# Scan kernel: two of 32 state products per group moved to TensorE transposes and ScalarE scaling

## The chip, the cores and the metric

One Trainium2 chip, all 8 cores, each working alone on 2 of the 16 batches. The time is the device time of the slowest core in microseconds (us), the median of several runs. The engines of a core are TensorE (PE; its weight loads are PEld), VectorE (DVE), ScalarE (ACT), GpSimd (POOL) and SyncE (SP), which issues the DMAs.

## What is computed

The input has 16 batches of 64 x 64 positions with 256 channels. A first layer multiplies each position by a gate found from a softmax. The second layer is a state-space block, applied to 64 sequences of 64 steps in each batch, and nearly all of the time goes into it:

```python
xz = jnp.einsum('btc,ec->bte', xr, W_in)
xc, z = jnp.split(xz, 2, axis=-1)          # 512 inner channels each
xc = silu(conv of 4 taps over xc)
x_dbl = jnp.einsum('btd,ed->bte', xc, W_xproj)   # dt_in (16), B (16), C (16)
dt = jax.nn.softplus(jnp.einsum('btr,dr->btd', dt_in, W_dt) + b_dt)
dA = jnp.exp(jnp.einsum('btd,ds->btds', dt, A))
dBu = jnp.einsum('btd,bts->btds', dt * xc, Bm)
h = dA_t * h + dBu_t                        # 16 states for each channel
y = jnp.einsum('bds,bs->bd', h, C_t)
y = (y + xc * D_skip) * silu(z)
out = rms_norm(y @ W_out) * ln_w + res
```

## The kernel before

**Groups and pairs.** A batch of 4096 tokens is worked in 8 groups of 512 tokens (8 sequences), so a core runs 16 groups. The 512 inner channels lie in 4 tiles of 128 partitions. A unit of the recurrence is one of the 16 states for one channel tile, and two channel tiles of one state make a pair: 32 pairs in a group, numbered w = 0 to 31; 0 to 15 belong to the first two channel tiles (the first half), 16 to 31 to the other two.

**What a pair goes through.** ScalarE writes the decay `exp(dt*A)` into PSUM (`hbank`, two places that take turns, L1253: two instructions of 128x512). GpSimd writes the drive `u*B` (L1345, up to three ahead). VectorE scans both into the state: in two halves in place in PSUM (L1560) where nothing else is to be done between, otherwise in one instruction of 128x1024 (L1587). Then the state is multiplied by the row C, which a DMA has spread over all partitions. For 21 pairs VectorE does this (L1567 and L1569 by halves, L1595 in one); for the 11 pairs in `POOL_PAIRS` the scan writes into the SBUF buffer `prod` and GpSimd multiplies there (L1334). `prod` has 4 slots. TensorE turns each product by eight 128x128 transposes that add up in PSUM (`ybank`, L871, `add_states`), so that y comes out with tokens on the partitions.

**Order.** Every engine runs one list of instructions in order, and they meet by semaphores only. Within pair w each engine has two half steps, v = 2w and 2w+1, in which the projections of the next group and the output of the last one are placed by tables of v (`CONV_PE`, `OUT_PE`, `OUT_ACT` and so on) or w (`OUT_DVE`, `GATE_DVE`). ScalarE's exps for pair w wait for the product (or, for a pair of GpSimd, the scan) of pair w-2, which had the same place in `hbank`. TensorE adds a product of VectorE in the pair after it (`sums`), and one of GpSimd right after the following one of VectorE; at w = 15 and 31 it adds all that is left. At w = 16 VectorE scans and then gates y with silu(z) (`gate`, L1518): for that all 16 products of the half must have been added. The gated y is turned back by TensorE (L851), copied by ScalarE (L1236, in pair 17) and the skip term is added (L864).

**The work of the other groups.** Output tiles of the group before: TensorE at v = 8, 18, 28, 38 (L819, L823), ScalarE's square, logarithm and exp at v = 10, 20, 30, 40 (L1212 to L1223), VectorE in pairs 5, 10, 15, 21 (L1501 between scan and product, L1507 after it). Convolution taps at v = 10, 20, 30, 40 and the three half steps after (L763); the two other projections at v = 6, 16, 26, 36 (L755) and 14, 24, 34, 46 (L792). The first group of a batch has no output to do and the last one no projection; in the last group of the first batch all engines already prepare the next batch. A group ahead of which nothing ran (two of them) has a prologue in which xc, dt and z are made one after the other (L673 to L709).

Of the kernel before, what the change touches and what calls it, by code (L numbers as in the profile page):

```python
# [34 lines left out]
P = 128  # L35
# [29 lines left out]
Z_PE = (14, 24, 34, 46)  # L65
XD_PE = 48
# [5 lines left out]
RT_ACT = (46, 60)  # L72
# [39 lines left out]
POOL_PAIRS = (1, 4, 7, 10, 12, 14, 17, 20, 23, 26, 29)  # L112
NP = len(POOL_PAIRS)
ND = PAIRS - NP
# [6 lines left out]

def dve_prods(w):

    if w < 0:
        return dve_prods(w + PAIRS) - ND
    return sum(not by_pool(u) for u in range(w))
# [9 lines left out]
def summed_through(w):  # L136

    return w + 1 + by_pool(w)
# [46 lines left out]
def build(nc, x, w123, b123, win_t, conv_w, conv_b, wxp, wdt_t, b_dt, a_log, d_skip, wout_t, ln_w,  # L185
# [7 lines left out]
    with ctx:  # L193
# [102 lines left out]
        gt4 = sb("gt4", [P, 5, TILES])  # L296
        ssq = sb("ssq", [P, GTILES])
        lms = sb("lms", [P, GTILES])
        rms = sb("rms", [P, GTILES])
        sqj = sb("sqj", [P, C])  # L300
# [92 lines left out]
        s_pp = sem("pool_prod_ready")  # L393
        s_sum = sem("sum_done")
# [11 lines left out]
        def row_there(eng, loaded, n, w):  # L406

            eng.wait_ge(loaded[w % 4], n * (16 * PAIRS // 4) + (16 * (w // 4) + 16))

# [20 lines left out]
        def _(sp):  # L430
# [148 lines left out]
        def _(pe):  # L579
# [106 lines left out]
            def prologue(n, q):  # L686
# [16 lines left out]
                pe.wait_ge(s_xdd, n + 1)  # L703
                for i in range(DK):
                    nc.tensor.matmul(psum[:, 1 + i, :], wdt[:, i * P:(i + 1) * P], xd, start=True,
                                     stop=True).then_inc(s_dtf, 1)
                for i in range(DK):
# [3 lines left out]
                    mm.then_inc(s_zf, 1)  # L711
                    if i == 2:

                        pe.wait_ge(s_dt, n * DK + 1)
                        pe.wait_ge(s_u, n * DK + 1)
# [4 lines left out]
                                                    + [(DT_PE[i], ("dt", i)) for i in (1, 3)])]  # L720

            def second_bank_free(who, n, outp):
# [13 lines left out]
                elif kind == "z":  # L736
                    pe.wait_ge(s_zd, n * DK + (i + 1))
                else:
# [3 lines left out]
            def project(v, n, q, outp):  # L742
# [25 lines left out]
                if XD_PE <= v < XD_PE + DK:  # L768
# [6 lines left out]
                    if k == DK - 1:  # L775
                        mm.then_inc(s_xdf, 1)
                for i in steps(DT_PE, v):
# [156 lines left out]
        def _(act):  # L934
# [166 lines left out]
            def prologue(n, q):  # L1101
# [29 lines left out]

            def project(v, n, q, first):

                for i in steps(CONV_ACT, v):
# [102 lines left out]
            def step(n, q, g, first, proj, outp, following):  # L1238

                for w in range(PAIRS):  # L1240
# [6 lines left out]
                    if by_pool(w - 2):  # L1247
# [68 lines left out]
        def _(pool):  # L1316
# [12 lines left out]
            def multiply_by_c(n, w):  # L1329

                row_there(pool, s_c, n, w)
# [42 lines left out]
        def _(dve):  # L1374
# [148 lines left out]
            def step(n, q, prev, proj, following):  # L1523
# [28 lines left out]
                def pair_in_halves(w):  # L1552
# [11 lines left out]
                    row_there(dve, s_c, n, w)  # L1564
# [7 lines left out]
                for w in range(PAIRS):  # L1572
                    half, s = divmod(w, NS)

                    if not by_pool(w) and not something_between(w):
# [10 lines left out]
                    state = prod[:, w % SLOTS, :, :] if by_pool(w) else decay  # L1586
# [3 lines left out]
                    if not by_pool(w):  # L1590

                        row_there(dve, s_c, n, w)
# [121 lines left out]
```

## Time and profile before

| | us |
|---|---|
| median of 3 runs (2172.87 to 2175.56) | 2174.3 |
| the profiled execution, its own time | 2175.38 |
| its span, slowest core (8 cores: 2162.0 to 2173.6) | 2173.6 |
| VectorE busy | 2023.1 (93%) |
| GpSimd busy | 1642.9 (76%) |
| ScalarE busy | 1511.1 (70%) |
| TensorE busy, matmuls | 1441.6 (66%) |
| mean granted TensorE clock, slowest core | 0.851 |

The busy shares are means over the whole span, which has two stretches of the first layer in which mostly VectorE and ScalarE work. A row of the timeline gives an instruction's start and its length up to its last write; the next instruction of the engine usually starts somewhat before that end, so the pace of an engine is read from start to start. For TensorE one 128x512 product of fp32 data shows as two matmul records, a transpose as one.

### The profile page before, as it was taken

How to read it: one execution, taken by the hardware profiler on the slowest of the kernel's cores; microseconds unless marked ns; L12 is line 12 of the kernel's file. 1: busy time of each engine (PE TensorE's matmuls, PEld its weight loads, DVE VectorE, ACT ScalarE, POOL GpSimd, SP SyncE).
4: the chain of work that ended last, by engine and by line, in shares of the span. 5: the costliest groups of instructions: out<-in, count | busy, mean ns of one | idle time of the engine just before them, and what ended most of it. 6: DMA issues, size and time to landing. Idle time of an engine off the chain costs nothing.

```text
span 2173.6 us, 22161 instructions; the slowest of 8 cores (2162.0 to 2173.6 us)
## 1 busy us (share of the span) xinstructions
PE 1441.6 (66%) x7092; PEld 996.1 (46%) x7092; DVE 2023.1 (93%) x1893; ACT 1511.1 (70%) x2243; POOL 1642.9 (76%) x756
## 2 busy tenths in 40 slices
PE   5000677978787878786660028778878787978755
PEld 2000345656555555555540024555555565656554
DVE  3699699999999999999889977999999999999997
ACT  3697367676767676768759927676777767676843
POOL 0000499999999999998930036999999999999995
PEclk9555799999898999898885569989999999999878
DMA  5100154555555555558740004555656666565653
GB/s 138 59 0 0 23 177 162 163 168 168 173 164 166 166 176 163 172 168 191 190 127 10 0 0 135 167 157 161 177 157 174 174 164 179 161 173 165 175 159 95
DMA packets 171166, 298.49 MB, mean 137 GB/s; under 512 B 20248, under 2 KB 38168, under 8 KB 170024
## 3 DMA queue, kind: packets, MB, share of 16 engines
q1 hardware_dynamic: 171048, 297.07, 47.0%
q8 instruction: 56, 0.92, 0.2%
q14 instruction: 62, 0.51, 0.1%
HBM read 287.46 MB, written 9.54 MB: 137 GB/s over the span
## 4 chain that ended last, share of the span: by engine, by line
DVE 38%; issue 23%; POOL 16%; ACT 10%; PE 8%; DMA 3%; SPq 1%; DVEq 0%; POOLq 0%; ACTq 0%
POOL drive L1345 10%; DVE psum L1560 8%; DVE psum L1587 7%; ACT arena L1079 6%; DVE arena L1424 6%; DVE prod L1587 6%; DVE prod L1569 4%; POOL prod L1334 4%; DVE prod L1595 3%; PE psum L871 2%; POOL xT L1362 2%; PE psum L621 1%; DMA arena<-bc_rows 1%; DVE prod L1567 1%; ACT arena L1091 1%
## 5 line engine op out<-in xcount | busy, mean ns | idle before, releaser
L1345 POOL TENSOR_TENSOR drive<-arena 128x1024 f32<-128x1024 f32 x512 | 1197.1, 2367 | 30.8 <-DMA arena<-bc_rows 22.3
L1253 ACT ACTIVATE psum<-arena,amat 128x512 f32<-128x512 f32 x1024 | 667.5, 685 | 337.7 <-DVE prod L1569 228.0
L871 PE MATMUL psum<-ident,prod 128*128 128x128 f32 x4096 | 572.9, 295 | 308.4 <-DVE prod L1569 190.6
L871 PEld LDWEIGHTS psum<-ident,prod 128*128 128x128 f32 x4096 | 502.0, 153 | 467.5 <-DVE prod L1569 296.2
L1560 DVE TENSOR_TENSOR_SCAN psum<-psum,drive 128x512 f32<-128x512 f32 x464 | 540.9, 1212 | 10.2 <-POOL drive L1345 6.9
L1334 POOL TENSOR_TENSOR prod<-prod,arena 128x1024 f32<-128x1024 f32 x176 | 415.3, 2360 | 34.9 <-DVE prod L1587 32.5
L1587 DVE TENSOR_TENSOR_SCAN prod<-psum,drive 128x1024 f32<-128x1024 f32 x176 | 401.7, 2282 | 4.9 <-ACT psum L1253 3.9
L1362 POOL TENSOR_TENSOR xT<-xT,arena 128x512 f32<-128x512 f32 x32 | 39.3, 1271 | 378.3 <-DVE arena L1459 378.3
L1424 DVE CUSTOM_DVE_ANT_0 arena<-arena 128x4096 f32<-128x4096 f32 x64 | 280.8, 4423 | 14.6 <-ACT arena L1079 13.0
L1079 ACT ACTIVATE arena<-arena,nm,x1c 128x4096 f32<-128x4096 f32 x64 | 243.1, 3799 | 11.9 <-DVE num L1424 11.8
L1587 DVE TENSOR_TENSOR_SCAN psum<-psum,drive 128x1024 f32<-128x1024 f32 x104 | 237.8, 2286 | 11.6 <-ACT psum L1253 11.2
L652 PE MATMUL psum<-ident,gt 128*128 128x128 f32 x128 | 19.8, 325 | 295.3 <-DVE gt L1453 293.1
L763 PE MATMUL psum<-raw,cdiag 128*128 128x512 f32 x448 | 215.4, 608 | 0.0
L1567 DVE TENSOR_TENSOR prod<-psum,arena 128x512 f32<-128x512 f32 x232 | 156.8, 676 | 1.0 <-DMA arena<-bc_rows 1.0
L1569 DVE TENSOR_TENSOR prod<-psum,arena 128x512 f32<-128x512 f32 x232 | 157.6, 680 | 0.0
L652 PEld LDWEIGHTS psum<-ident,gt 128*128 128x128 f32 x128 | 18.8, 236 | 296.2 <-issue 151.8
L1595 DVE TENSOR_TENSOR prod<-psum,arena 128x1024 f32<-128x1024 f32 x104 | 126.7, 1218 | 0.3
L763 PEld LDWEIGHTS psum<-raw,cdiag 128*128 128x128 f32 x448 | 80.3, 197 | 64.4 <-issue 64.4
L792 PE MATMUL psum<-win,arena 128*128 128x512 f32 x224 | 106.6, 598 | 2.1 <-DVE osb L1507 2.1
L819 PE MATMUL psum<-wout,arena 128*128 128x256 f32 x448 | 107.4, 383 | 0.0
L755 PE MATMUL psum<-arena,win 128*128 128x512 f32 x224 | 105.6, 594 | 0.0
L819 PEld LDWEIGHTS psum<-wout,arena 128*128 128x128 f32 x448 | 85.0, 194 | 26.3 <-issue 14.0
(151 smaller groups left out, 1631.6 us busy)
## 6 DMA issues: line engine op xcount, KB each, us to landing
arena<-bc_rows SPq DMA_DIRECT2D x1024, 256.0 KB, 3.9
arena<-x SPq DMA_DIRECT2D x32, 256.0 KB, 8.9
arena<-x_rows SPq DMA_DIRECT2D x8, 1024.0 KB, 8.4
out<-osb SPq DMA_DIRECT2D x32, 256.0 KB, 4.0
win<-win_t SPq DMA_DIRECT2D x1, 1024.0 KB, 11.9
bc_rows<-arena SPq DMA_DIRECT2D x16, 64.0 KB, 3.0
wout<-wout_t SPq DMA_DIRECT2D x1, 512.0 KB, 4.7
wx<-wxp SPq DMA_DIRECT2D x1, 256.0 KB, 8.7
```

Of the source, the lines that this page charges most:

```text
L763: mm = nc.tensor.matmul(seq(pbank[:, 0, :]), cdiag[:, i, tap, :], raw[:, i, :, tap:tap + T], start=(tap == 0), stop=(tap == TAPS - 1))
L819: nc.tensor.matmul(bank[:, 0:C], yg[:, yg_slot(q, k), i * P:(i + 1) * P], wout[:, k, :], start=(k == 0), stop=(k == DK - 1))
L871: last = nc.tensor.matmul(ybank[:, kk, m * P:(m + 1) * P], prod[:, w % SLOTS, kk, m * P:(m + 1) * P], ident[:], start=False, stop=(w % NS ...
L1079: nc.scalar.activation(ee[:, i % 2, :], x0b, ACT.Exp, bias=nm[:, 2, i:i + 1], scale=x1c[:, i:i + 1], accum_out=den[:, i:i + 1]).then_inc(s ...
L1253: nc.scalar.activation(hbank[:, w % 2, kk, :], dt_sb[:, q, k, :], ACT.Exp, scale=amat[:, k, s:s + 1]).then_inc(s_da, 1)
L1334: nc.gpsimd.tensor_tensor(pair, pair, c_sb[:, w % 4:w % 4 + 1, :].to_broadcast([P, 2, GT]), ALU.mult).then_inc(s_pp, 1)
L1345: nc.gpsimd.tensor_tensor(drive[:, (n * PAIRS + w) % DRIVES, :, :], u_sb[:, q, 2 * half:2 * half + 2, :], b_sb[:, w % 4:w % 4 + 1, :].to_b ...
L1424: nc.vector.tensor_tensor_reduce(out=ee[:, i % 2, :], in0=ee[:, i % 2, :], in1=x2b, scale=1.0, scalar=0.0, op0=ALU.mult, op1=ALU.add, accu ...
L1560: nc.vector.tensor_tensor_scan(slot[:, kk, :], slot[:, kk, :], drive[:, (n * PAIRS + w) % DRIVES, kk, :], 0.0, ALU.mult, ALU.add).then_inc ...
L1569: nc.vector.tensor_tensor(prod[:, w % SLOTS, 1, :], slot[:, 1, :], c_sb[:, w % 4, :], ALU.mult).then_inc(s_pr, 1)
L1587: nc.vector.tensor_tensor_scan(wide(state), wide(decay), wide(drive[:, (n * PAIRS + w) % DRIVES, :, :]), 0.0, ALU.mult, ALU.add).then_inc( ...
L1595: nc.vector.tensor_tensor(prod[:, w % SLOTS, :, :], decay, c_sb[:, w % 4:w % 4 + 1, :].to_broadcast([P, 2, GT]), ALU.mult).then_inc(s_pr, 1)
```

## The change

The 32 products of a group are shared out anew. Pairs 9 and 14 become turned pairs (`TURNED_PAIRS`); GpSimd's pairs 10, 12 and 14 are replaced by 11 and 13, so it has 10; VectorE has 20 (it loses 9, 11 and 13 and gains 10 and 12).

A turned pair is scanned in one instruction into `prod`, as a pair of GpSimd is. TensorE then transposes the eight blocks into the pair's own place in `hbank`, in pair w+1 between its two half steps (`turn_states`). There the tokens lie on the partitions, and C is one number for each partition, so ScalarE scales with it as a pointer: four copies of 128x256 back into `prod` (`turned_times_c`), ahead of its exps for pair w+2, which need that place. TensorE adds the scaled states to `ybank` by two fp32 products of 128x512 with the identity (`add_turned_states`), as the last addition after the next product of VectorE. C by columns is made once in a group: four small transposes of `xd` and one copy (`c_columns`). A turned pair needs no row of C, so two of 64 row loads fall away. To make room `sqj` is dropped, and the squares go into `osb`. `RT_ACT` moves one 128x512 activation from v = 46 to 48.

```diff
+CT_PE = 54
+CT_ACT = 54
...
-RT_ACT = (46, 60)
+RT_ACT = (48, 60)
...
-POOL_PAIRS = (1, 4, 7, 10, 12, 14, 17, 20, 23, 26, 29)
+POOL_PAIRS = (1, 4, 7, 11, 13, 17, 20, 23, 26, 29)
+TURNED_PAIRS = (9, 14)
...
-ND = PAIRS - NP
+NTU = len(TURNED_PAIRS)
+ND = PAIRS - NP - NTU
...
+def by_vector(w):
+    return not by_pool(w) and not turned_pair(w)
...
-    return w + 1 + by_pool(w)
+    return w + 1 + (not by_vector(w))
...
+        c_cols = sb("c_cols", [P, 2, GTILES, NS])
...
-        sqj = sb("sqj", [P, C])
...
             def c_row(n, q, w):
-                if by_pool(w - 4):
-                    sp.wait_ge(s_pp, n * NP + (pool_prods(w - 3) + POOL_CREDIT))
+                if turned_pair(w):
+                    return
+                u = w - 4
+                while turned_pair(u):
+                    u -= 4
+                if by_pool(u):
+                    sp.wait_ge(s_pp, n * NP + (pool_prods(u + 1) + POOL_CREDIT))
                 else:
-                    sp.wait_ge(s_pr, n * ND + (dve_prods(w - 3) + PROD_CREDIT))
+                    sp.wait_ge(s_pr, n * ND + (dve_prods(u + 1) + PROD_CREDIT))
                 bcast(c_sb, w, q, 1, s_c)
...
                 pe.wait_ge(s_xdd, n + 1)
+                c_columns(psum[:, 0, :])
                 for i in range(DK):
...
+                    if i == 1:
+                        pe.wait_ge(s_ct, n + 1)
                     if i == 2:
...
-                                                    + [(DT_PE[i], ("dt", i)) for i in (1, 3)])]
+                                                    + [(DT_PE[i], ("dt", i)) for i in (1, 3)]
+                                                    + [(CT_PE, ("ct", 0))])]
...
+                    second_bank_free(("ct", 0), n, outp)
+                    c_columns(pbank[:, 1, :])
                 for i in steps(DT_PE, v):
                     pe.wait_ge(s_xdd, n + 1)
...
+            def turn_states(n, w):
+                pe.wait_ge(s_h, n * PAIRS + (w + 1 + H_CREDIT))
+                for m in range(GTILES):
+                    for kk in range(2):
+                        last = nc.tensor.transpose(wide(hbank[:, w % 2, :, :])[:, (2 * m + kk) * P:(2 * m + kk + 1) * P],
+                                                   prod[:, w % SLOTS, kk, m * P:(m + 1) * P], ident[:])
+                last.then_inc(s_tu, 1)
+            def add_turned_states(n, w):
+                pe.wait_ge(s_ts, GTILES * (n * NTU + turned_pairs(w + 1)))
+                states = wide(prod[:, w % SLOTS, :, :]).rearrange("p (m k e) -> p k m e", m=GTILES, k=2)
+                for kk in range(2):
+                    last = nc.tensor.matmul(ybank[:, kk, :].rearrange("p (m e) -> p m e", m=GTILES), ident[:],
+                                            states[:, kk, :, :], start=False, stop=(w % NS == NS - 1),
+                                            skip_group_check=True)
+                last.then_inc(s_sum, 1)
             def sums(n, w):
-                if not by_pool(w):
+                if by_vector(w):
                     pe.wait_ge(s_pr, n * ND + (dve_prods(w + 1) + PROD_CREDIT))
                     add_states(n, w)
-                    if w % NS and by_pool(w - 1):
+                    for u in (w - 2, w - 1):
+                        if w % NS > 1 and by_pool(u) and (u == w - 1 or turned_pair(w - 1)):
+                            pe.wait_ge(s_pp, n * NP + (pool_prods(u + 1) + POOL_CREDIT))
+                            add_states(n, u)
+                    if w % NS == 1 and by_pool(w - 1):
                         pe.wait_ge(s_pp, n * NP + (pool_prods(w) + POOL_CREDIT))
                         add_states(n, w - 1)
+                    if w % NS and turned_pair(w - 1):
+                        add_turned_states(n, w - 1)
+            def c_columns(bank):
+                for m in range(GTILES):
+                    last = nc.tensor.transpose(bank[:, m * 2 * NS:(m + 1) * 2 * NS], xd[0:2 * NS, m * P:(m + 1) * P],
+                                               ident[0:2 * NS, 0:2 * NS])
+                last.then_inc(s_ctf, 1)
             def step(n, q, proj, outp, following):
                 for w in range(PAIRS):
                     half, s = divmod(w, NS)
                     for v in (2 * w, 2 * w + 1):
+                        if v % 2 and turned_pair(w - 1):
+                            turn_states(n, w - 1)
                         if proj:
...
                     copy_dt(n, q, i, psum[:, 1 + i, :])
+                c_columns(n, q, psum[:, 0, :])
...
+            def c_columns(n, q, bank):
+                act.wait_ge(s_ctf, n + 1)
+                if n > 1:
+                    act.wait_ge(s_ts, GTILES * (n - 1) * NTU)
+                nc.scalar.activation(c_cols[:, q, :, :],
+                                     bank[:, 0:GTILES * 2 * NS].rearrange("p (m s i) -> p m s i", m=GTILES, i=2)[:, :, :, 1],
+                                     ACT.Copy).then_inc(s_ct, 1)
+            def turned_times_c(n, q, w):
+                act.wait_ge(s_tu, n * NTU + turned_pairs(w + 1))
+                if turned_pairs(w + 1) == 1:
+                    act.wait_ge(s_ct, n + 1)
+                turned = wide(hbank[:, w % 2, :, :])
+                states = wide(prod[:, w % SLOTS, :, :])
+                for m in range(GTILES):
+                    nc.scalar.activation(states[:, m * 2 * P:(m + 1) * 2 * P], turned[:, m * 2 * P:(m + 1) * 2 * P],
+                                         ACT.Copy, scale=c_cols[:, q, m, w % NS:w % NS + 1]).then_inc(s_ts, 1)
             def project(v, n, q, first):
+                if v == CT_ACT:
+                    c_columns(n, q, pbank[:, 1, :])
                 for i in steps(CONV_ACT, v):
...
                 act.wait_ge(s_of, n * GTILES + (i + 1))
-                nc.scalar.activation(sqj[:], bank[:, 0:C], ACT.Square, accum_out=ssq[:, i:i + 1]).then_inc(s_sq, 1)
+                if i == 0:
+                    act.wait_ge(s_st, n * 32 + STORE_CREDIT)
+                nc.scalar.activation(osb[:, i, :], bank[:, 0:C], ACT.Square, accum_out=ssq[:, i:i + 1]).then_inc(s_sq, 1)
...
-                    if by_pool(w - 2):
+                    if turned_pair(w - 2):
+                        turned_times_c(n, q, w - 2)
+                    elif by_pool(w - 2):
                         act.wait_ge(s_h, n * PAIRS + (w - 1 + H_CREDIT))
                     else:
                         act.wait_ge(s_pr, n * ND + (dve_prods(w - 1) + PROD_CREDIT))
                     for kk in range(2):
                         v, k = 2 * w + kk, 2 * half + kk
+                        if turned_pair(w - 2):
+                            act.wait_ge(s_ts, GTILES * (n * NTU + turned_pairs(w - 2)) + 2 * kk + 2)
                         nc.scalar.activation(hbank[:, w % 2, kk, :], dt_sb[:, q, k, :], ACT.Exp,
...
                     dve.wait_ge(s_db, n * PAIRS + (w + 1 + DRIVE_CREDIT))
-                    if by_pool(w):
+                    if not by_vector(w):
                         dve.wait_ge(s_sum, n * PAIRS + (summed_through(w - SLOTS) + SUM_CREDIT))
                     decay = hbank[:, w % 2, :, :]
```

## Rows read from the trace of the kernel before

**Rows 1.** Busy time by engine in one group; engines' us and counts, granted clock, DMA.
```profile
core 1: us, PE busy (x) PEld busy (x) DVE busy (x) ACT busy (x) POOL busy (x), PEclk, DMA share, GB/s
738.00:842.00 104.00, 83.92 (x433) 57.07 (x432) 103.91 (x98) 75.87 (x121) 100.95 (x46) 0.95 0.54 168
```

**Rows 2.** Waits of VectorE: us in total, times, longest.
```profile
DVE psum L1587 <- ACT psum L1253: 11.2, 4, 3.9
DVE arena L1518 <- PE psum L871: 10.5, 10, 2.1
```

**Rows 3.** Timeline of VectorE, pairs 9 to 16: start us, length us, then the instruction.
```profile
715.63 2.34 DVE L1560 TENSOR_TENSOR_SCAN psum<-psum,drive 128x512 f32<-128x512 f32 x2
...
719.06 2.28 DVE L1587 TENSOR_TENSOR_SCAN prod<-psum,drive 128x1024 f32<-128x1024 f32 x1
...
722.09 2.34 DVE L1560 TENSOR_TENSOR_SCAN psum<-psum,drive 128x512 f32<-128x512 f32 x2
...
725.52 2.28 DVE L1587 TENSOR_TENSOR_SCAN prod<-psum,drive 128x1024 f32<-128x1024 f32 x1
727.72 2.32 DVE L1560 TENSOR_TENSOR_SCAN psum<-psum,drive 128x512 f32<-128x512 f32 x2
...
731.13 2.28 DVE L1587 TENSOR_TENSOR_SCAN prod<-psum,drive 128x1024 f32<-128x1024 f32 x1
733.44 2.30 DVE L1587 TENSOR_TENSOR_SCAN psum<-psum,drive 128x1024 f32<-128x1024 f32 x1
...
736.02 1.22 DVE L1595 TENSOR_TENSOR prod<-psum,arena 128x1024 f32<-128x1024 f32 x1
...
737.48 2.29 DVE L1587 TENSOR_TENSOR_SCAN psum<-psum,drive 128x1024 f32<-128x1024 f32 x1
739.68 1.27 DVE L1518 TENSOR_TENSOR arena<-psum,arena 128x512 f32<-128x512 f32 x2
```

**Rows 4.** Timeline of TensorE in the same pairs.
```profile
715.77 1.96 PE L871 MATMUL psum<-ident,prod 128*128 128x128 f32 x16 [0.96 <-DVE prod L1569]
717.57 1.88 PE L763 MATMUL psum<-raw,cdiag 128*128 128x512 f32 x4
719.29 1.03 PE L871 MATMUL psum<-ident,prod 128*128 128x128 f32 x8
...
729.18 1.89 PE L819 MATMUL psum<-wout,arena 128*128 128x256 f32 x8
730.91 0.38 PE L823 MATMUL psum<-ident,arena 128*128 128x128 f32 x2
...
737.29 1.97 PE L871 MATMUL psum<-ident,prod 128*128 128x128 f32 x16 [2.33 <-DVE prod L1595]
739.10 1.88 PE L763 MATMUL psum<-raw,cdiag 128*128 128x512 f32 x4
```

**Rows 5.** ScalarE by line: count, busy us, mean ns of one, idle before and releasers.
```profile
L1253 ACT ACTIVATE psum<-arena,amat 128x512 f32<-128x512 f32 x1024 | 667.5, 685 | 337.7 <-DVE prod L1569 228.0 <-DVE prod L1595 53.8 <-DVE prod L1587 51.1
L1236 ACT ACTIVATE arena<-psum 128x512 f32<-128x512 f32 x64 | 36.5, 597 | 38.8 <-PE psum L851 38.8
L1212 ACT ACTIVATE sqj<-psum 128x256 f32<-128x256 f32 x64 | 23.8, 371 | 11.2 <-PE psum L841 5.2 <-PE psum L823 4.6
```

**Rows 6.** Timeline of ScalarE, exps of two pairs and a square.
```profile
715.75 1.31 ACT L1253 ACTIVATE psum<-arena,amat 128x512 f32<-128x512 f32 x2 [1.59 <-DVE prod L1569]
717.00 0.36 ACT L1212 ACTIVATE sqj<-psum 128x256 f32<-128x256 f32 x1
```

**Rows 7.** Timeline of GpSimd: the drives of pairs 13 and 14, then the product of 12.
```profile
724.01 4.70 POOL L1345 TENSOR_TENSOR drive<-arena 128x1024 f32<-128x1024 f32 x2
728.63 2.38 POOL L1334 TENSOR_TENSOR prod<-prod,arena 128x1024 f32<-128x1024 f32 x1
```

**Rows 8.** VectorE in the group before: its gate, and the scan of pair 18.
```profile
635.76 1.29 DVE L1518 TENSOR_TENSOR arena<-psum,arena 128x512 f32<-128x512 f32 x2 [0.16 <-PE psum L871]
640.81 2.35 DVE L1560 TENSOR_TENSOR_SCAN psum<-psum,drive 128x512 f32<-128x512 f32 x2 [0.43 <-ACT psum L1253]
```

**Rows 9.** First group of a batch: GpSimd's hold on pair 15, TensorE's additions, the gate.
```profile
317.65 2.35 DVE L1560 TENSOR_TENSOR_SCAN psum<-psum,drive 128x512 f32<-128x512 f32 x2 [1.21 <-POOL drive L1345]
...
321.23 3.67 PE L871 MATMUL psum<-ident,prod 128*128 128x128 f32 x16 [3.13 <-DVE prod L1569]
324.70 3.11 PE L763 MATMUL psum<-raw,cdiag 128*128 128x512 f32 x4
325.01 1.29 DVE L1518 TENSOR_TENSOR arena<-psum,arena 128x512 f32<-128x512 f32 x2 [1.63 <-PE psum L871]
```

More of the change, by code:

```diff
@@ L108, with turned_pair, turned_pairs, c_rows @@
 SUM_LAG = 1
-POOL_PAIRS = (1, 4, 7, 10, 12, 14, 17, 20, 23, 26, 29)
+POOL_PAIRS = (1, 4, 7, 11, 13, 17, 20, 23, 26, 29)
+TURNED_PAIRS = (9, 14)
 NP = len(POOL_PAIRS)
-ND = PAIRS - NP
+NTU = len(TURNED_PAIRS)
+ND = PAIRS - NP - NTU
 def by_pool(w):
     return w % PAIRS in POOL_PAIRS
+def turned_pair(w):
+    return w % PAIRS in TURNED_PAIRS
+def by_vector(w):
+    return not by_pool(w) and not turned_pair(w)
+def turned_pairs(w):
+    if w < 0:
+        return turned_pairs(w + PAIRS) - NTU
+    return sum(turned_pair(u) for u in range(w))
+def c_rows(w):
+    return sum(not turned_pair(u) for u in range(w % 4, w + 1, 4))
+C_ROWS = tuple(c_rows(PAIRS - 4 + i) for i in range(4))
 def dve_prods(w):
@@ L125, in dve_prods @@
         return dve_prods(w + PAIRS) - ND
-    return sum(not by_pool(u) for u in range(w))
+    return sum(by_vector(u) for u in range(w))
 def pool_prods(w):
@@ L393, in build @@
         s_pp = sem("pool_prod_ready")
+        s_tu = sem("states_turned")
+        s_ts = sem("turned_states_times_c")
+        s_ctf = sem("c_columns_full")
+        s_ct = sem("c_columns_ready")
         s_sum = sem("sum_done")
@@ L408, in row_there, with c_there @@
             eng.wait_ge(loaded[w % 4], n * (16 * PAIRS // 4) + (16 * (w // 4) + 16))
+        def c_there(eng, n, w):
+            eng.wait_ge(s_c[w % 4], 16 * (n * C_ROWS[w % 4] + c_rows(w)))
         def conv_count(n):
@@ L737, in second_bank_free @@
                     pe.wait_ge(s_zd, n * DK + (i + 1))
+                elif kind == "ct":
+                    pe.wait_ge(s_ct, n + 1)
                 else:
@@ L776, in project @@
                         mm.then_inc(s_xdf, 1)
+                if v == CT_PE:
+                    pe.wait_ge(s_xdd, n + 1)
+                    second_bank_free(("ct", 0), n, outp)
+                    c_columns(pbank[:, 1, :])
                 for i in steps(DT_PE, v):
@@ L1329, in multiply_by_c @@
             def multiply_by_c(n, w):
-                row_there(pool, s_c, n, w)
+                c_there(pool, n, w)
                 pool.wait_ge(s_h, n * PAIRS + (w + 1 + H_CREDIT))
@@ L1563, in pair_in_halves @@
                     first_halves[0] += 1
-                    row_there(dve, s_c, n, w)
+                    c_there(dve, n, w)
                     dve.wait_ge(s_sum, n * PAIRS + (summed_through(w - SLOTS) + SUM_CREDIT))
@@ L1573, in step @@
                     half, s = divmod(w, NS)
-                    if not by_pool(w) and not something_between(w):
+                    if by_vector(w) and not something_between(w):
                         pair_in_halves(w)
@@ L1582, in step @@
                     dve.wait_ge(s_db, n * PAIRS + (w + 1 + DRIVE_CREDIT))
-                    if by_pool(w):
+                    if not by_vector(w):
                         dve.wait_ge(s_sum, n * PAIRS + (summed_through(w - SLOTS) + SUM_CREDIT))
                     decay = hbank[:, w % 2, :, :]
-                    state = prod[:, w % SLOTS, :, :] if by_pool(w) else decay
+                    state = decay if by_vector(w) else prod[:, w % SLOTS, :, :]
                     nc.vector.tensor_tensor_scan(wide(state), wide(decay), wide(drive[:, (n * PAIRS + w) % DRIVES, :, :]), 0.0,
@@ L1589, in step @@
                     between(w)
-                    if not by_pool(w):
-                        row_there(dve, s_c, n, w)
+                    if by_vector(w):
+                        c_there(dve, n, w)
                         dve.wait_ge(s_sum, n * PAIRS + (summed_through(w - SLOTS) + SUM_CREDIT))
```

## The prediction

> **What bounds the kernel now.** I read the busy time by engine for one group first. In 104 us VectorE is busy for 103.91 and GpSimd for 100.95, while TensorE has 83.92 and ScalarE 75.87 [rows 1]. So inside the groups VectorE is the bound, with GpSimd 3 us behind it, and both of the others have room. The waits of VectorE come next: over the whole run it waited only 11.2 us for decays and 10.5 us, in 10 waits, for the additions that its gate needs [rows 2]. VectorE has no slack, so each us that it is spared is a gain, and each us that it has to wait is a loss. The question is therefore read from the timelines of pairs 9 to 16, the only place that the change touches in a big way. From scan 9 at 715.63 to the gate at 739.68 it is 24.05 us [rows 3], and 12 of the 16 groups of a core look like this one.
>
> **What is taken off VectorE.** From start to start a pair in halves takes 3.43 us (715.63 to 719.06), a pair that is only scanned 2.20 (725.52 to 727.72), one scanned and multiplied with an output tile between 4.04 (733.44 to 737.48), one scanned only but with an output tile 3.03 (719.06 to 722.09) [rows 3]. Before, pairs 9 to 16 are 3.43, 3.03, 3.43, 2.20, 3.41, 2.31, 4.04 and 2.20 to the gate. After, pair 9 is 2.20, pair 10 (now with product and output) 4.04, 11 2.20, 12 3.43, 13 and 14 2.20 each, 15 4.04, and 2.20 to the gate: 22.51. Without any new wait the group gains 1.54 us. In the four groups without an output tile at pairs 10 and 15 (the first and last of a batch) the gain is one product, 3.43 - 2.20 = 1.23. GpSimd loses one product of 2.38 us [rows 7], so it stays behind VectorE: its demand becomes 98.6 us for a group. In the order of its list it is closer: product 11 can start when scan 11 ends (9.2 us after scan 9 starts, by the times below) and ends at 11.6; drives of 2.35 us [rows 7] then end at 14.0, 16.3 and, with product 13 between, 21.0, against scans 14, 15 and 16 at 14.8, 17.0 and 21.3. So GpSimd costs nothing as long as VectorE waits for the others; without that cover it would be late by some tenths at pair 16.
>
> **The wait at pair 11.** Its decays can't be written before ScalarE has scaled the turned state 9, which waits for TensorE. Time from scan 9. TensorE first adds products 8 and 7: it starts at 0.14 and goes on to the taps at 1.94 [rows 4]. Two taps take 1.72 (717.57 to 719.29), so the half step v = 20, one tap, ends at 2.80. The state 9 is long there. Eight transposes go at half of 1.80 us for 16 (737.29 to 739.10), and the last is done 0.17 later (737.29 plus 1.97 against 739.10) [rows 4]: 3.87, and with 0.1 for the signal ScalarE starts at 3.97. A scaled copy of 128x256 has no row. Its bounds: a square of that size takes 0.37, an exp of twice the size with a pointer scale 0.685 [rows 5]. A plain copy of twice the size takes 0.597, so 256 columns are worth 0.23; two exps start 0.625 apart (715.75 to 717.00) [rows 6], which gives 0.40 for one scaled copy, between 0.26 and 0.5 at the ends. Four are 1.60, then the two exps 0.625 and 0.685 and 0.1 for the signal: scan 11 starts at 6.98. VectorE is free at 2.20 + 4.04 = 6.24. It waits 0.74 (0.2 to 1.2 by the bounds). What is queued behind TensorE's transposes are its taps, with a slack of several us; behind ScalarE's wait are only its exps.
>
> **The wait of the gate.** The second turned pair is 14, and scan 16 and the gate follow. The gate needs all 16 additions. In the order of the list, once product 15 is made TensorE adds 15, then 13, then the turned 14. Time from the start of product 15. Now TensorE starts 1.27 later (736.02 to 737.29) and needs 1.81 for 16 transposes [rows 4]; the gate can start at 3.66 for VectorE (736.02 to 739.68 [rows 3]), and TensorE is ready before, at 3.35. After, the two products with the identity come behind. They have no row of their own; the nearest are two taps, of the same size and type, 1.72 [rows 4]. I take that (bounds 0.9, as for transposes of as many columns, and 3.0 as in the row of 3.11 at a lower clock [rows 9]). The gate starts at 1.27 + 1.81 + 1.72 + 0.17 + 0.1 = 5.07, so 1.41 us of waiting. Scan 16 itself waits for the turned 14: TensorE comes to it late, behind product 12's additions (12.8), the output tile (1.73 + 0.22: 729.18 to 730.91, and 2 transposes [rows 4]) and a tap, at 17.4; transposes, scaling and exps as above then let scan 16 start some 0.3 after VectorE is free. That lies inside the 1.41 and costs nothing more, as the gate waits for TensorE either way.
>
> **The sum for a group in the middle**: 22.51 + 0.74 + 1.41 = 24.66 against 24.05, so 0.6 us slower; for 12 groups 7.2 us. Four of the 12 now have a low clock at the gate and lose 0.16 there and 0.43 at scan 18 [rows 8]; TensorE will have more to do before it, and I give these 2.4 us back (0 to 2.4).
>
> **The four groups at the ends of batches** have a shorter cover: pair 10 is in halves and VectorE is free at 2.20 + 3.43 = 5.63, so pair 11 waits 1.35 with TensorE at full clock. There it often isn't: 16 transposes took 3.5 us (321.23 to 324.70) and the gate has a wait of 1.63 already [rows 9], to which the identity products add 1.7 to 3. Against that stand the 1.23 saved and, in a first group, up to 1.21 of waiting for a drive [rows 9] that a shorter list of GpSimd removes. This is 0 to 5 us for each; I take 2, in all 8.
>
> **Small parts.** In the two prologues the four small transposes and a copy stand on the path before dt: four at 0.11 [rows 4] and about 0.3 for the copy, 1.5 us in all (0 to 2). In the other groups they are at v = 54 beside additions, with a dt product of 0.86 to cover them: nothing. The DMA waits of SP change only in which product frees a row of C; the rows land several us before use: nothing. The squares into `osb` wait for a store that ended a group's quarter earlier: nothing. `RT_ACT` moves 0.8 us of ScalarE, which has 28 us of room in a group [rows 1]: nothing.
>
> Sum: 7.2 - 2.4 + 8 + 1.5 = 14.3 us on the profiled execution of 2175.4 (span 2173.6); the median of before is 1.1 below that execution, so I set it on 2174.3: **2188.6**.
>
> **One rule against it.** Records of transposes in the trace are 1.97 us for 16, so they overlap [rows 4]. The Trainium skill, TensorE: Matmul & The Clock Gate, in its part on PE-mode transpose, gives about 275 ns for a 128x128 transpose in a kernel. If the eight state transposes stood behind one another at that price, pair 11 would wait 1.3 us more, and 12 groups would make it 2204; the pace in the rows speaks against it, and I give it 0.03.
>
> **Rivals.**
> - *The waits vanish (faster).* If scaling were at the low bound and TensorE's identity products as cheap as transposes, the waits would be 0.2 and 0.6, and a group would gain 0.7; with the ends of batches at no loss 12 x 0.7 = 9, so 2165. With no wait at all it would be 12 x 1.54 + 4 x 1.23 = 23, 2151. It decides at waits of 1.54 us together in a group. For it: ScalarE and TensorE have room on average [rows 1]. Against: both chains are serial. Chance 0.14.
> - *Forecast*, 2178.6 to 2205: 0.6.
>
> **Numbers.** About 0.2% (4.3 us) is what a measurement can tell from no change. Faster 0.14, same 0.18, slower 0.68 (forecast, the clock and the rule together). The range is 2168 to 2205: it leaves out most of the faster case and the clock, about 0.18.
>
> **What would show it.** Right: VectorE waits of about 0.7 us before scan 11 for ScalarE, about 0.3 before scan 16, about 1.1 before the gate for the identity products, in each group; VectorE's busy time about 22 us less. Wrong: no wait before the gate, or scaled copies far from 0.40 us apart, or a GpSimd that is late with its drives. A time under 2170 would mean that the serial chain is shorter than I read it.

## The result, and the profile after

| | before | after |
|---|---|---|
| median of 22 runs each, us | 2174.95 | 2184.52 |
| ratio to before, 95% interval | | 1.0025 (1.0015 to 1.0036) |
| span of the profiled execution, slowest core | 2173.6 | 2186.2 |
| VectorE busy | 2023.1 | 2001.8 |
| GpSimd busy | 1642.9 | 1607.4 |
| TensorE busy, matmuls | 1441.6 | 1507.2 |
| ScalarE busy | 1511.1 | 1556.0 |

The change makes the kernel slower by a quarter of a percent, about 5.4 us (0.0025 x 2175; 3.3 to 7.8 by the interval). I had forecast 14.3 us: the sign is right, the size is not.
VectorE is spared 21.3 us of work, as forecast (about 22), and the time does not fall. The waits of VectorE in the changed kernel say where it went (us in total, times, longest):

```profile
DVE prod L1703 <- ACT psum L1369: 19.8, 25, 2.6
DVE arena L1634 <- PE psum L943: 18.0, 15, 3.2
...
DVE psum L1703 <- ACT psum L1369: 14.5, 17, 4.0
```

L1703 is the scan in one instruction, L1369 the exps, L1634 the gate and L943 the identity products. The gate is now held up 15 times in the 16 groups, 18.0 us in all, by an instruction that the kernel before did not have; before, the additions held it up for 10.5 us [rows 2]. Both new waits stand in the timeline of VectorE in a middle group, which answers to [rows 3]; the first row is the scan of pair 9:

```profile
824.43 2.27 DVE L1703 TENSOR_TENSOR_SCAN prod<-psum,drive 128x1024 f32<-128x1024 f32 x1
826.63 2.27 DVE L1703 TENSOR_TENSOR_SCAN psum<-psum,drive 128x1024 f32<-128x1024 f32 x1
...
831.10 2.29 DVE L1703 TENSOR_TENSOR_SCAN prod<-psum,drive 128x1024 f32<-128x1024 f32 x1 [0.37 <-ACT psum L1369]
...
841.09 2.27 DVE L1703 TENSOR_TENSOR_SCAN psum<-psum,drive 128x1024 f32<-128x1024 f32 x1
...
845.39 2.30 DVE L1703 TENSOR_TENSOR_SCAN psum<-psum,drive 128x1024 f32<-128x1024 f32 x1 [0.20 <-ACT psum L1369]
848.71 1.29 DVE L1634 TENSOR_TENSOR arena<-psum,arena 128x512 f32<-128x512 f32 x2 [1.02 <-PE psum L943]
...
952.20 1.29 DVE L1634 TENSOR_TENSOR arena<-psum,arena 128x512 f32<-128x512 f32 x2 [1.02 <-PE psum L943]
```

Read from start to start: pair 10 takes 4.47 us (826.63 to 831.10) where 4.04 is free of waits, so pair 11 waits 0.43. From scan 15 to the gate it is 7.62 (841.09 to 848.71) where 4.04 + 2.20 would do, so the second turned pair costs 1.38. The last row is the same gate one group later, 103.49 us on. That distance, from one first-half gate to the next, is the best measure in this kernel. In the changed kernel 92 of the 96 middle groups (12 on each of 8 cores) lie within 0.1 us of 103.49.

Before, it does not repeat so well. Only 30 of the 96 are near 103.24 (up to 103.3); the median is 103.56. In the rows of the windows view below come the window, its length, the busy time (and instructions) of TensorE, its weight loads, VectorE, ScalarE and GpSimd, then the granted clock and the DMA share and GB/s. They are two groups of the kernel before (core 1), each from gate to gate, and the first 8 us of each:

```profile
635.76:739.68 103.92, 86.49 (x426) 59.95 (x426) 103.40 (x97) 75.22 (x120) 99.98 (x46) 0.92 0.54 167
739.68:842.94 103.26, 83.18 (x426) 56.33 (x425) 103.17 (x98) 75.29 (x120) 100.21 (x46) 0.95 0.54 169
635.76:643.76 8.00, 8.00 (x41) 5.31 (x41) 7.57 (x8) 4.57 (x8) 8.00 (x5) 0.87 0.56 174
739.68:747.68 8.00, 8.00 (x44) 5.42 (x43) 8.00 (x10) 4.60 (x8) 8.00 (x5) 1.00 0.57 187
```

All 66 of the longer groups have a granted clock below full within 8 us of one of their two gates. The group from 635.76 is one, and its waits stand in [rows 8]. So against an undisturbed group of before a middle group loses 0.25 us, and against the median one it loses nothing.

The two chains behind the waits, first ScalarE and then TensorE in the same stretch:

```profile
828.30 1.57 ACT L1237 ACTIVATE prod<-psum,c_cols 128x256 f32<-128x256 f32 x4 [1.50 <-PE psum L934]
829.74 2.54 ACT L1369 ACTIVATE psum<-arena,amat 128x512 f32<-128x512 f32 x4
...
842.60 1.57 ACT L1237 ACTIVATE prod<-psum,c_cols 128x256 f32<-128x256 f32 x4 [0.76 <-PE psum L934]
```

```profile
842.34 1.02 PE L811 MATMUL psum<-raw,cdiag 128*128 128x512 f32 x2
844.92 1.97 PE L923 MATMUL psum<-ident,prod 128*128 128x128 f32 x16 [1.56 <-DVE prod L1711]
846.72 1.88 PE L943 MATMUL psum<-prod,ident 128*128 128x512 f32 x4
848.44 1.88 PE L811 MATMUL psum<-raw,cdiag 128*128 128x512 f32 x4
```

Four scaled copies take 1.44 (828.30 to 829.74), 0.36 each. TensorE stands idle for 1.56 us, then (844.92) adds products 15 and 13, and only then the turned states 14, which ScalarE had ready at 844.2 (842.60 + 1.57), before product 15 was. The two identity products take 1.72 (846.72 to 848.44), and the gate follows at 848.71.

### The profile page after: what moved, and what is told of

Its sections match the earlier page's. It is cut to its first block, busy times and chain, and to the rows that moved or that the text cites. A ratio compares the mean times of both kernels' runs of the same rounds, so it can differ in the third digit from the quotient of the medians.

```text
span 2186.2 us, 22597 instructions; the slowest of 8 cores (2166.5 to 2186.2 us)
## 1 busy us (share of the span) xinstructions
PE 1507.2 (69%) x7284; PEld 1025.1 (47%) x7284; DVE 2001.8 (92%) x1821; ACT 1556.0 (71%) x2387; POOL 1607.4 (74%) x740
## 4 chain that ended last, share of the span: by engine, by line
DVE 40%; issue 19%; PE 13%; ACT 12%; POOL 9%; DMA 5%; SPq 1%; DVEq 0%; POOLq 0%; ACTq 0%
DVE prod L1703 9%; DVE psum L1676 7%; DVE psum L1703 7%; ACT arena L1166 6%; DVE arena L1540 6%; POOL drive L1461 5%; PE psum L923 4%; DVE prod L1685 4%; POOL prod L1450 3%; DVE prod L1711 3%; DMA arena<-bc_rows 2%; POOL xT L1478 2%; ACT psum L1369 2%; PE psum L663 1%; PE psum L943 1%
## 5 line engine op out<-in xcount | busy, mean ns | idle before, releaser
L1369 ACT ACTIVATE psum<-arena,amat 128x512 f32<-128x512 f32 x1024 | 663.7, 686 | 226.2 <-DVE prod L1685 156.0
L923 PE MATMUL psum<-ident,prod 128*128 128x128 f32 x3840 | 535.9, 295 | 256.8 <-DVE prod L1685 148.6
L923 PEld LDWEIGHTS psum<-ident,prod 128*128 128x128 f32 x3840 | 469.0, 152 | 415.9 <-DVE prod L1685 245.6
L1676 DVE TENSOR_TENSOR_SCAN psum<-psum,drive 128x512 f32<-128x512 f32 x408 | 474.7, 1209 | 3.6 <-POOL drive L1461 2.8
L1703 DVE TENSOR_TENSOR_SCAN prod<-psum,drive 128x1024 f32<-128x1024 f32 x192 | 436.3, 2279 | 21.3 <-ACT psum L1369 19.8
L1450 POOL TENSOR_TENSOR prod<-prod,arena 128x1024 f32<-128x1024 f32 x160 | 376.7, 2354 | 61.7 <-DVE prod L1703 59.5
L1540 DVE CUSTOM_DVE_ANT_0 arena<-arena 128x4096 f32<-128x4096 f32 x64 | 280.8, 4421 | 15.8 <-ACT arena L1166 14.3
L1703 DVE TENSOR_TENSOR_SCAN psum<-psum,drive 128x1024 f32<-128x1024 f32 x116 | 264.8, 2283 | 20.8 <-ACT psum L1369 14.5
L1711 DVE TENSOR_TENSOR prod<-psum,arena 128x1024 f32<-128x1024 f32 x116 | 140.6, 1212 | 0.3
L1683 DVE TENSOR_TENSOR prod<-psum,arena 128x512 f32<-128x512 f32 x204 | 136.9, 671 | 2.9 <-DMA arena<-bc_rows 2.9
L1685 DVE TENSOR_TENSOR prod<-psum,arena 128x512 f32<-128x512 f32 x204 | 137.7, 675 | 0.0
```

The source lines that it names most:

```text
L923: last = nc.tensor.matmul(ybank[:, kk, m * P:(m + 1) * P], prod[:, w % SLOTS, kk, m * P:(m + 1) * P], ident[:], start=False, stop=(w % NS ...
L1450: nc.gpsimd.tensor_tensor(pair, pair, c_sb[:, w % 4:w % 4 + 1, :].to_broadcast([P, 2, GT]), ALU.mult).then_inc(s_pp, 1)
L1540: nc.vector.tensor_tensor_reduce(out=ee[:, i % 2, :], in0=ee[:, i % 2, :], in1=x2b, scale=1.0, scalar=0.0, op0=ALU.mult, op1=ALU.add, accu ...
L1676: nc.vector.tensor_tensor_scan(slot[:, kk, :], slot[:, kk, :], drive[:, (n * PAIRS + w) % DRIVES, kk, :], 0.0, ALU.mult, ALU.add).then_inc ...
L1685: nc.vector.tensor_tensor(prod[:, w % SLOTS, 1, :], slot[:, 1, :], c_sb[:, w % 4, :], ALU.mult).then_inc(s_pr, 1)
L1703: nc.vector.tensor_tensor_scan(wide(state), wide(decay), wide(drive[:, (n * PAIRS + w) % DRIVES, :, :]), 0.0, ALU.mult, ALU.add).then_inc( ...
```

## The experiments

The theory under test is that of the serial waits: VectorE is spared 1.5 us in a middle group and gives it back at two places, by a chain through TensorE and ScalarE at pair 11 and by the order of the additions at the gate. Each experiment has the distance of two gates in a middle group as its sharp number (the table has the median of the middle groups). The lines below are of that gate, one for each end of a distance.

| kernel | middle group, us | ratio to before (95%) |
|---|---|---|
| before | 103.24 at best, median 103.56 | 1 |
| changed, once more | 103.49 | 1.0047 (1.0011 to 1.0083) |
| additions reordered | 102.35 | 0.9964 (0.9937 to 0.9992) |
| transposes earlier, first time | 103.07 | 1.0045 (1.0006 to 1.0083) |
| transposes earlier, second time | 103.08 | 1.0000 (0.9968 to 1.0032) |
| one identity product left out | 102.63 | 0.9963 (0.9935 to 0.9990) |
| two of four scalings left out | 103.03 | 0.9979 (0.9942 to 1.0016) |
| only pair 9 turned | 103.32 | 0.9995 (0.9969 to 1.0021) |
| only pair 14 turned | 104.28 | 1.0056 (1.0031 to 1.0080) |
| reordered and earlier | 101.99 | 0.9893 (0.9874 to 0.9913) |
| three turned pairs, of that | 104.93 | 1.0069 (1.0049 to 1.0090) |

**The changed kernel once more.**

> The changed kernel once more, for its time beside the variants. Theory of the serial waits: in a middle group VectorE waits 0.43 us at pair 11, 0.28 at pair 16 and 1.1 at the gate, against 1.5 us spared, so such a group costs 0.2 us more than before; the rest of the loss is at the ends of batches. Some 5 us slower than before, 2177 to 2184. Rival (the loss comes from a general slowing, of clock or memory): middle groups differ from each other and from 103.49 us by more than 0.5.

The middle group is 103.49 us again, on all cores, so the rival fails for the groups as a whole. But in four of the eight cores, those with a mean granted clock of 0.845 for 0.859, one group took 106.7 to 109.0 at a granted clock of 0.78 to 0.82. In two of them another took 104.2 and 104.4; in the latter VectorE waited up to 0.9 us for a drive of GpSimd. The ratio makes it 10 us slower than before, where I had expected 5; its interval (2 to 18 us) holds both.

**The additions in another order.**

```diff
 def sums(n, w):
+    if w == NS - 1:
+        pe.wait_ge(s_pp, n * NP + (pool_prods(w - 1) + POOL_CREDIT))
+        add_states(n, w - 2)
+        add_turned_states(n, w - 1)
+        pe.wait_ge(s_pr, n * ND + (dve_prods(w + 1) + PROD_CREDIT))
+        add_states(n, w)
-    if by_vector(w):
+    elif by_vector(w):
```

> Only the order of TensorE's additions at pair 15 is changed: product 13, then the turned states 14, then product 15, so that the identity products stand in the time in which TensorE waits for product 15. Theory of the serial waits: the wait of the first gate (1.1 us in a middle group) falls to 0 to 0.1, a middle group goes from 103.5 to 102.4 us, the ends of batches gain 1 to 2 each: 12 x 1.1 + 4 x 1.5 = 19, about 2162, faster than before by 12. Rival (VectorE's time is only handed to another bound, GpSimd's drives 3 us behind): the gate wait turns into waits for drives, a middle group stays above 103.2 and the time above 2175.

```profile
842.80 1.27 DVE L1640 TENSOR_TENSOR arena<-psum,arena 128x512 f32<-128x512 f32 x2
...
945.16 1.27 DVE L1640 TENSOR_TENSOR arena<-psum,arena 128x512 f32<-128x512 f32 x2
```

The gate has no wait any more, and the group is 102.36 us here. The wait of 1.1 us is gone and comes back nowhere else, so GpSimd is not a bound yet. TensorE of the same core shows why (838 us and on):

```profile
838.39 1.03 PE L923 MATMUL psum<-ident,prod 128*128 128x128 f32 x8
839.41 1.99 PE L943 MATMUL psum<-prod,ident 128*128 128x512 f32 x4
841.24 1.04 PE L923 MATMUL psum<-ident,prod 128*128 128x128 f32 x8
```

The identity products start at 839.41, in the time in which TensorE had been idle, and only one set of eight transposes is left after product 15. The time is 0.36% (0.08 to 0.63%) under before, against 12 us or 0.55% forecast.

**The transposes earlier.** The edit is `if v % 2 == 0 and turned_pair(w - 1)` for `if v % 2 and ...`.

> Only the place of the state transposes on TensorE is changed: ahead of the first half step of the pair and not between the two. Theory of the serial waits: for pair 9 TensorE is free at 1.9 us after the scan's start and the state is there at 2.4, so transposes start 0.3 earlier than now, the wait at pair 11 falls from 0.43 to about 0.1, the gate stays as it is: 12 x 0.3 = 4 us less than the changed kernel, about 2176. Rival (the taps that are put off delay the projection chain and the additions): the gate or the output tile waits longer and the time doesn't fall or rises.

> The kernel with the state transposes ahead of the first half step once more, for its time, which was unclear: its middle groups measured 103.07, so 12 x 0.42 = 5 us less than the changed kernel and some more at the ends, which puts it within 2 us of the kernel before. Rival (the transposes ahead of a tap cost the ends of batches): the time is that of the changed kernel or above.

The first of the two came out 10 us slower than before, where 2 had been expected. All cores ran at a lower clock for a part of its profiled execution (mean 0.79 to 0.81, with groups of 106 to 111 us), so the group is the better guide: the middle group was already 103.08 in the undisturbed part:

```profile
1478.22 1.26 DVE L1634 TENSOR_TENSOR arena<-psum,arena 128x512 f32<-128x512 f32 x2
...
1581.30 1.26 DVE L1634 TENSOR_TENSOR arena<-psum,arena 128x512 f32<-128x512 f32 x2
```

The second has 103.07 to 103.11 in all but 8 of its 96 middle groups and a time equal to that of before (1.0000), as expected. Scan 11 follows scan 10 (821.52) after 4.06 us and has no wait:

```profile
825.58 2.29 DVE L1703 TENSOR_TENSOR_SCAN prod<-psum,drive 128x1024 f32<-128x1024 f32 x1
```

The whole wait of pair 11 is gone, 0.42 of 0.43, where I had expected 0.3.

**One of the two identity products left out.** `for kk in range(1)` in `add_turned_states`; the second channel tile of a turned pair isn't added.

> Leaves out one of the two identity products of each turned pair, so its second channel tile lacks that state. Theory of the serial waits: the gate waits for exactly these, so the gate wait of a middle group falls by the 0.86 us of one product, from 1.1 to about 0.25, and the time by 12 x 0.86 + 4 x 0.9 = 14, to about 2167. Rival (the gate is late for something else): the wait stays near 1.1 and the time within 3 us of the changed kernel.

```profile
845.02 1.29 DVE L1634 TENSOR_TENSOR arena<-psum,arena 128x512 f32<-128x512 f32 x2 [0.16 <-PE psum L943]
...
947.65 1.29 DVE L1634 TENSOR_TENSOR arena<-psum,arena 128x512 f32<-128x512 f32 x2 [0.16 <-PE psum L943]
```

102.63: 0.86 us less, to the hundredth one product, and the gate wait is 0.16 for 1.02. What the gate waits for is these products. The time is 0.9963 of before, which is the 2167 expected.

**Two of the four scalings left out.** In `turned_times_c`, `for m in (0, 2)` with `then_inc(s_ts, 2)`.

> Leaves out two of the four scaled copies of each turned pair, so half of its tokens are added without C. Theory of the serial waits: the chain to the next exps is 0.72 us shorter (two copies at 0.36). At pair 11 of a middle group that is more than the wait of 0.43, which goes; scan 16 is in time, but the gate still waits for TensorE's additions, with 1.40 as before, of which the 0.28 only move to it. A middle group goes from 103.49 to 103.07, and each end of a batch gains up to 0.7 at pair 11: about 7 us under the changed kernel, near 2173 to 2177. Rival (ScalarE's time counts as such, beyond the two waits): a middle group falls by 1.0 or more.

```profile
825.59 2.28 DVE L1703 TENSOR_TENSOR_SCAN prod<-psum,drive 128x1024 f32<-128x1024 f32 x1
...
835.58 2.27 DVE L1703 TENSOR_TENSOR_SCAN psum<-psum,drive 128x1024 f32<-128x1024 f32 x1
...
843.20 1.29 DVE L1634 TENSOR_TENSOR arena<-psum,arena 128x512 f32<-128x512 f32 x2 [1.15 <-PE psum L943]
```

The middle group is 103.03, so 0.46 us of the 1.44 taken off ScalarE (0.72 at each turned pair) count. They are those of pair 11, whose scan has no wait any more; from scan 15 to the gate it is still 7.62 us. In a middle group ScalarE's time has a price only as far as it is in the chain of pair 11.

**One turned pair instead of two.** `TURNED_PAIRS = (9,)` and `(14,)`; the other pair goes to VectorE.

> Pair 14 goes back to VectorE (in halves), pair 9 stays turned; GpSimd keeps its 10 products, VectorE has 21. Theory of the serial waits: a middle group pays one product (3.43 - 2.20 = 1.23) and is rid of the 0.28 before scan 16 and the 1.12 before the gate, so it goes from 103.49 to about 103.3 us. At the ends of batches the same product stands against gate waits of 0.5 to 2.9. The time lies between before and the changed kernel, about 2175 to 2180. Rival (two turned pairs cost as such, by ScalarE's load): a middle group falls by more than 0.6.

> Pair 9 goes back to VectorE (in halves), pair 14 stays turned; VectorE has 21 products. Theory of the serial waits: a middle group pays 1.23 for the product and is rid of the 0.43 at pair 11, so it goes from 103.49 to 104.3 us, 12 x 0.8 = 10 us more; the ends of batches save waits of 2 to 3 at pair 11 for 1.23, 1 us each. In all about 2185. Rival (pair 9 costs more than its wait shows): a middle group stays at 103.5 or below.

First the gate with pair 9 alone turned, then scan 11 with pair 14 alone:

```profile
841.87 1.27 DVE L1634 TENSOR_TENSOR arena<-psum,arena 128x512 f32<-128x512 f32 x2
```

```profile
827.42 2.28 DVE L1703 TENSOR_TENSOR_SCAN prod<-psum,drive 128x1024 f32<-128x1024 f32 x1
```

Each has lost its wait. The groups are 103.32 and 104.28, both within 0.02 of what the waits give. Seen the other way, turning pair 14 gains 1.23 and costs 1.38 by the rows above; the group grows by 0.17 (103.32 to 103.49). Turning pair 9 gains 1.23 and costs 0.43, and the group shrinks by 0.79 (104.28 to 103.49). The times are 1 us under before (2175 to 2180 expected) and 12 us over it (2185 expected).

**Reordered and earlier.** Both edits, and in the prologue `c_columns` of TensorE behind the dt products.

> The additions of pair 15 in the order 13, turned 14, 15, the state transposes ahead of the first half step, and in the prologue the small transposes after the dt products. Theory of the serial waits: the two effects are apart and add up, a middle group goes from 103.49 by 1.14 and 0.42 to 101.93 us (all of the 1.5 that the change spares VectorE), the prologue gets back 0.36 us each time: about 2155 to 2160, 0.7 to 0.9% faster than before. Rival (a bound of GpSimd or TensorE stands close behind): the middle group stays above 102.2.

```profile
831.77 0.41 DVE L1629 TENSOR_TENSOR osb<-osb,psum 128x256 f32<-128x256 f32 x1
832.27 2.30 DVE L1709 TENSOR_TENSOR_SCAN psum<-psum,drive 128x1024 f32<-128x1024 f32 x1
834.61 1.29 DVE L1640 TENSOR_TENSOR arena<-psum,arena 128x512 f32<-128x512 f32 x2
...
936.60 1.29 DVE L1640 TENSOR_TENSOR arena<-psum,arena 128x512 f32<-128x512 f32 x2
```

101.99 us against 101.93 expected; the median time is 2155.6 us, 1.1% (0.9 to 1.3%) under before and better than both kernels. That is somewhat more than the 0.7 to 0.9% expected, which were reckoned from the undisturbed group of before, 103.24, and not from its median. GpSimd is busy for 98.13 of 102.00 us in such a group, so it has some 4 us left:

```profile
740.00:842.00 102.00, 86.66 (x437) 58.83 (x436) 101.87 (x94) 78.05 (x129) 98.13 (x45) 0.95 0.54 166
```

**A third turned pair on top of it.** `TURNED_PAIRS = (9, 14, 20)`, GpSimd with 22 and 24 for 20 and 23.

> As the kernel with both, and pair 20 is turned as well (GpSimd has 22 and 24 in place of 20 and 23), so VectorE has 19 products. Theory of the serial waits: pair 20 is followed by 21 with an output tile, which covers the chain as pair 10 does, and one more product of 1.2 us is spared in a group: 100.8 us if ScalarE, which has its long silu at pair 22, is in time; that is 17 us under the kernel with both, 2140. Rival: ScalarE's list (scaling 1.44, exps, then 5 us of silu with two table loads) makes scans 23 or 24 late by 1 to 3 us in each group, and the time is not below that of the kernel with both.

```profile
864.75 2.29 DVE L1709 TENSOR_TENSOR_SCAN prod<-psum,drive 128x1024 f32<-128x1024 f32 x1 [0.91 <-ACT psum L1375]
870.23 2.35 DVE L1682 TENSOR_TENSOR_SCAN psum<-psum,drive 128x512 f32<-128x512 f32 x2 [3.19 <-ACT psum L1375]
```

```profile
861.95 1.58 ACT L1243 ACTIVATE prod<-psum,c_cols 128x256 f32<-128x256 f32 x4 [2.98 <-PE psum L934]
863.39 1.33 ACT L1375 ACTIVATE psum<-arena,amat 128x512 f32<-128x512 f32 x2
864.74 1.28 ACT L1312 ACT_TABLE_LOAD   x1
866.03 1.48 ACT L1312 ACTIVATE arena<-arena 128x1536 f32<-128x1536 f32 x1
...
868.21 1.28 ACT L1030 ACT_TABLE_LOAD   x1
869.50 2.53 ACT L1375 ACTIVATE psum<-arena,amat 128x512 f32<-128x512 f32 x4
```

The rival held. ScalarE waits 2.98 us for the transposes and scales for 1.44, and the silu with its two table loads stands behind both; the next exps begin at 869.50, and VectorE stands idle for 3.19 us, besides 0.91 at the pair before. The two waits, 4.10, less the 1.23 that the third pair spares make 2.87; the group grew by 2.94 (101.99 to 104.93).

## Why the prediction was right and wrong

**Right.** VectorE was the bound and each us of waiting counted; 1.54 us spared in a group. The gate: forecast 1.41 of waiting from scan 15 on, measured 1.38, by the identity products at the forecast 1.72. Pair 16 waits for its exps inside that, 0.26 (841.09 to 845.39, less 4.04) against 0.3. Pair 11 waits for ScalarE. Moving or leaving out a link moved the group by that link's length, up to the size of the wait that it feeds.

**Where it was wrong: the sizes of the sum**, 14.3 us forecast and 5.4 measured. The sign came out right, but not by the whole of the argument: the middle groups, 7.2 - 2.4 = 4.8 us of the forecast, turned out to lose nothing, and the ends of the batches alone make the kernel slower. The parts below add up to 3.0 - 3.3 + 7.0 = 6.7, within the 3.3 to 7.8 of the measurement.
- *The middle groups, 7.2 us for twelve.* The step that failed is the wait at pair 11, put at 0.74, the term with the largest error: it is 0.43, which is 3.7 us for twelve groups. I took 0.40 for one scaled copy, within bounds of 0.26 and 0.5; it is 0.36, 0.16 us less for four. TensorE's transposes were done 0.10 earlier than I had it (ScalarE starts 3.87 after scan 9, not 3.97), and the rest is signal time. With 1.38 for 1.41 this makes 0.25 a group against an undisturbed group of before, so 3.0 us.
- *The clock at the gate, -2.4.* I had four of the twelve groups lose 0.6 by a lower clock. In the trace about eight of twelve are longer (66 of 96), by 0.45 on average. Over the 25 half groups in the middle (twelve whole groups and a half one), the medians of the eight cores are 621.2 and 673.7 us before, where 25 undisturbed halves would be 1291.4: 3.5 us were lost. After, they are 621.0 and 673.6, 0.2 above the undisturbed sum. The middle of the batches is thus no slower at all, 3.0 - 3.3. Why the clock no longer falls near the gates was not tested. TensorE now stands idle ahead of product 15 for 1.56 us, where it was 2.33 [rows 4].
- *The ends of batches, 8, and the prologue, 1.5.* The way from the last middle gate of the first batch to its end is 115.5 us before and 118.8 after, then 259.5 and 261.7 over the softmax, the prologue and the next first group, and 103.7 and 105.2 in the last one (medians of the cores): 3.3 + 2.2 + 1.5 = 7.0 (9.5 forecast); in the second run of the changed kernel they are 5, 1.4 and 1.8. All of the loss lies here. The cause I gave is there. In the first group of the second batch, without an output tile to cover the chain, pair 11 waits 2.49 us on core 6, where I had 1.35 at full clock:

```profile
1354.72 2.29 DVE L1703 TENSOR_TENSOR_SCAN prod<-psum,drive 128x1024 f32<-128x1024 f32 x1 [2.49 <-ACT psum L1369]
1369.24 2.30 DVE L1703 TENSOR_TENSOR_SCAN psum<-psum,drive 128x1024 f32<-128x1024 f32 x1 [1.02 <-ACT psum L1369]
1372.07 1.29 DVE L1634 TENSOR_TENSOR arena<-psum,arena 128x512 f32<-128x512 f32 x2 [0.53 <-PE psum L943]
```

```profile
1346.68 3.48 PE L923 MATMUL psum<-ident,prod 128*128 128x128 f32 x16 [3.15 <-DVE prod L1685]
...
1350.86 1.03 PE L934 MATMUL psum<-ident,prod 128*128 128x128 f32 x8
```

```profile
1346.00:1350.00 4.00, 3.32 (x17) 3.32 (x18) 4.00 (x5) 1.30 (x2) 4.00 (x2) 0.57 0.66 229
```

  The prologue costs 0.48 us each time, from the copy of `xd` to the first exps 8.82 for 8.34, not 0.75; moved behind the dt products TensorE's part gave 0.36 of it back (8.46). The last group repeats well enough to be compared between the experiments: its medians are 103.7 us before, 105.2 with both pairs turned, 102.9 with pair 9 alone and 104.7 with pair 14 alone. So there turned pair 14 costs 2.3 us net of the product that it spares, and pair 9 costs 0.5. The end of the first batch varies by up to 8 us between cores, which hides terms of 1 us; what its 3.3 us are made of stays open.

**The rivals.** That the waits just eat the gain is what the middle of the batches does. By its time, some 2180 us, the result lies at the border of that rival and the forecast. The two chains were real, so the fast rival fell, but it fell to one order of three additions: with the other order the kernel is faster than before. Eight state transposes went in 0.87 us (827.23 to 828.10 on TensorE), 0.11 us each, while the mean length of one record was 295 ns before. The rule of the Trainium skill, TensorE: Matmul & The Clock Gate, part on PE-mode transpose, about 275 ns for a 128x128 transpose of bf16 in a kernel, thus comes near the length of a record here, of fp32, and not the pace.

## What to carry to other kernels

Work taken off the bounding engine is worth its length less the waits of the chain that replaces it; write that chain down link by link in the order of each engine's list, and look for the last instruction before each consumer. When a new operation is ready early, put it ahead of the wait in the list and not behind it: here the same work in another order went from a loss of 0.25 to a gain of 0.9 us in a group, both against the undisturbed group of before. An engine at 75% can still be full where its long operations lie, as ScalarE was for the third turned pair.

## What the runs showed of the hardware that was not expected

```profile
407.00:415.00 8.00, 8.00 (x38) 5.62 (x37) 6.45 (x6) 4.58 (x12) 8.00 (x4) 0.81 0.72 194
415.00:423.00 8.00, 8.00 (x23) 3.90 (x22) 7.59 (x6) 5.29 (x9) 5.74 (x4) 0.81 0.28 46
423.00:431.00 8.00, 8.00 (x43) 6.26 (x42) 6.62 (x6) 4.01 (x11) 8.00 (x4) 0.81 0.49 154
```

The columns are those of the windows row above: TensorE is busy for all of the 8 us of each, VectorE for 6.45 to 7.59. In this stretch TensorE, not VectorE, is the bound: one tap paces at 1.05 us (410.30 to 411.35) where it paces at 0.86 else. TensorE's reserve in a group shrank from some 20 us (83.92 busy of 104, [rows 1]) to 15 (88.42 busy of 103.49). Whole executions show the same. In those in which a core's mean granted clock was only 0.725 to 0.755, the core took 2199 to 2219 us before (14 readings) and 2256 to 2276 us after (10 readings); at 0.84 to 0.87 the medians are 2168.5 and 2173.3.
